# The layer norm at eight stage heads in two halves of four batches, with fewer filler matmuls ahead of four stages

**Profile.** One profiled execution on the slowest core, in us unless ns is written; L12 is line 12 of the kernel. 1 busy time (PEld: TensorE's weight loads), 2 busy tenths in 40 slices (PEclk: granted clock), 3 DMA queues, 4 the chain that ended last, 5 costly groups with the idle time before them and its releaser, 6 DMA issues. The chain is left out here.

```text
span 969.8 us, 15994 instructions
## 1 busy us (share of the span) xinstructions
PE 861.3 (89%) x6228; PEld 615.6 (63%) x6232; DVE 477.8 (49%) x1024; ACT 301.6 (31%) x479; POOL 210.8 (22%) x224
## 2 busy tenths in 40 slices
PE   5987769898999888998998999999998887898995
PEld 3765255443444777667887666666687566786774
DVE  3797694766783449334421222222225589542324
ACT  3323623334556126552111111211112332022330
POOL 0000000456879201000230000000060100243550
PEclk9998799878999999998999999999999989799998
DMA  7603126324220100004990011111031000622324
GB/s 258 211 1 107 34 64 166 98 52 98 55 52 2 56 1 1 3 3 160 392 366 6 28 39 39 35 42 33 22 87 56 10 2 2 195 92 82 106 92 136
DMA packets 63980, 79.66 MB, mean 82 GB/s; under 512 B 8787, under 2 KB 57155, under 8 KB 62627
## 3 DMA queue, kind: packets, MB, share of 16 engines
q1 hardware_dynamic: 58467, 67.55, 22.7%
q0 software_dynamic: 3408, 9.32, 2.8%
q10 hardware_dynamic: 2032, 1.77, 0.6%
HBM read 54.61 MB, written 23.61 MB: 81 GB/s over the span
## 5 line engine op out<-in xcount | busy, mean ns | idle before, releaser
L1725 PE MATMUL PS<-arena,XN 128*128 x368 | 134.0, 506 | 1.1 <-ACT XN L1798 1.1
L1677 PE MATMUL PS<-XNT,arena 128*128 128x256 f32 x448 | 104.8, 392 | 0.9 <-ACT CTX L1804 0.5
L926 DVE TENSOR_REDUCE arena<-PS 128x2 f32<-128x512 f32 x128 | 81.5, 684 | 36.7 <-PE PS L806 36.3
L1725 PEld LDWEIGHTS PS<-arena,XN 128*128 128x128 f32 x368 | 66.3, 190 | 51.7 <-issue 45.6
L1677 PEld LDWEIGHTS PS<-XNT,arena 128*128 128x128 f32 x448 | 88.0, 198 | 14.4 <-ACT CTX L1804 0.9
L1936 DVE TENSOR_TENSOR CTX<-CTX,PS 128x640 f32<-128x640 f32 (+1 forms) x46 | 26.7, 579 | 126.5 <-ACT CTX L1812 126.5
L1047 PE MATMUL PS<-ident 128*128 128x128 f32 x594 | 78.1, 292 | 10.9 <-PEq L2387 10.9
L905 ACT ACTIVATE arena<-PS 128x1024 f32<-128x1024 f32 x64 | 65.2, 1023 | 66.4 <-PE PS L828 63.8
L1047 PEld LDWEIGHTS PS<-ident 128*128 128x128 f32 x594 | 75.5, 207 | 13.4 <-issue 13.0
L764 POOL TENSOR_TENSOR arena<-arena 128x1024 f32<-128x1024 f32 x32 | 75.1, 2351 | 34.6 <-PE PS L853 33.8
L1744 PE MATMUL PS<-arena,XN 128*128 x322 | 77.5, 380 | 1.6 <-DVE XN L1940 1.6
(11 more groups left out here) (298 smaller groups left out, 1324.3 us busy)
## 6 DMA issues: line engine op xcount, KB each, us to landing
arena<-in_l2f_gate_up SPq DMA_DIRECT2D x10, 1280.0 KB, 15.9
arena<-in_l2f_down SPq DMA_DIRECT2D x10, 640.0 KB, 14.9
scr_k<-arena SPq DMA_DIRECT2D x24, 192.0 KB, 2.6
arena<-scr_k SPq DMA_DIRECT2D x8, 576.0 KB
arena<-scr_q SPq DMA_DIRECT2D x24, 192.0 KB
arena<-in_l3f_gate_up SPq DMA_DIRECT2D x10, 352.0 KB, 4.6
named_rows<-arena SPq DMA_DIRECT2D x1, 2955.5 KB, 25.8
arena<-named_rows SPq DMA_DIRECT2D x23, 128.5 KB, 2.0
```

The lines of the kernel that those rows point to most:

```text
L926: nc.vector.tensor_reduce(MX[:, b, PC * k:PC * k + PC], PS[:, (RING * (2 * b + k // HH) + k % HH) % 2, :].rearrange("p (c s) -> p c s", c=PC),
L1677: t = nc.tensor.matmul(PS[:, n % 4, half * QUARTER:(half + 1) * QUARTER], WSGU[p // 4][:, c, half * cols + starts[k]:half * cols + starts[ ...
L1725: i = nc.tensor.matmul(GU[:, lo:hi], ROWST[:, t % 2, c, :], WGU[:, bass.ds(expert[t], 1), c, lo:hi], start=(c == 0), stop=(c == DC - 1))
```

**Starting point.**

| what | value |
|---|---|
| median of three runs | 973.11 us |
| profiled execution, its own time / its span | 971.58 us / 969.8 us |
| TensorE matmul busy | 861.3 us (89% of the span) |
| VectorE busy | 477.8 us (49%) |
| GpSimd busy | 210.8 us (22%) |
| granted TensorE clock, whole span | 0.951 of full speed |
| granted clock, 146 to 152 us (head of layer 1 attention) | 1.00 |
| granted clock, 445 to 452 us (head of layer 2 feed-forward) | 0.76 |
| granted clock, 829 to 837 us (head of layer 3 feed-forward) | 0.79 |
| VectorE waiting for rstd at the eight stage heads | 14.2 us in 8 waits |
| layer 2 attention: XN written from / key projection on TensorE until | 361.97 us / 363.77 us |
| layer 3 attention: XN written from / key projection on TensorE until | 750.88 us / 756.46 us |

**Reference program.**

```python
x = x + _L0_xattn_ref(_layernorm(x, axis=-1), ctx_2048, ...)
x = x + _L0_ffn_ref(_layernorm(x, axis=-1), L0_ffn_w_fc, L0_ffn_w_proj)
x = x + _L1_xattn_ref(_layernorm(x, axis=-1), ctx_2048, ...)
x = x + _L1_ffn_ref(_layernorm(x, axis=-1), ...)
x = x + _L2_xattn_ref(_layernorm(x, axis=-1), ctx_2048, ...)
x = x + _L2_ffn_ref(_layernorm(x, axis=-1), ...)
x = x + _L3_xattn_ref(_layernorm(x, axis=-1), ctx_2048, ...)
x = x + _L3_ffn_ref(_layernorm(x, axis=-1), ...)
```

**Modification.** row_stats and normalise are replaced at all eight stage heads by layer_norm, which takes statistics and variances of batches 0 to 3, then of batches 4 to 7, and then normalises four and four. GpSimd raises each half in an instruction of its own. The fillers ahead of the layer 1 attention go from 24 to 18, of the layer 1 feed-forward from 24 to 14, and of the two mixture stages from 22 to 14 each. Those of the other stages stay. In the layer 1 attention four memsets on VectorE move from behind the statistics to ahead of them.

```diff
-def normalise(nc, T, source, target, done):
-
-    for b in range(B):
-        nc.vector.tensor_scalar(target(b), source(b), T.mv[:, b, 0:1], T.rstd[:, b:b + 1],
-                                ALU.subtract, ALU.mult).then_inc(done, 1)
+def batches_of(half):
+
+    return range(half * B // 2, (half + 1) * B // 2)
+
+
+def layer_norm(nc, dve, steps, T, target, var_ready, rstd_ready, xn_ready):
+
+    for half in range(2):
+        some = slice(half * B // 2, (half + 1) * B // 2)
+        for b in batches_of(half):
+            steps.mark(nc.vector.bn_stats(T.bn[:, b, :], T.X[:, b, :]))
+        steps.settle()
+        for b in batches_of(half):
+            steps.mark(nc.vector.bn_aggr(T.mv[:, b, :], T.bn[:, b, :]))
+        steps.settle()
+        nc.vector.tensor_scalar(T.vareps[:, some], T.mv[:, some, 1], LN_EPS, None, ALU.add).then_inc(var_ready, 1)
+    for half in range(2):
+        dve.wait_ge(rstd_ready, half + 1)
+        for b in batches_of(half):
+            nc.vector.tensor_scalar(target(b), T.X[:, b, :], T.mv[:, b, 0:1], T.rstd[:, b:b + 1],
+                                    ALU.subtract, ALU.mult).then_inc(xn_ready, 1)
+
+
+def rstd_in_halves(nc, pool, T, var_ready, rstd_ready):
+
+    for half in range(2):
+        some = slice(half * B // 2, (half + 1) * B // 2)
+        pool.wait_ge(var_ready, half + 1)
+        nc.gpsimd.tensor_tensor(T.rstd[:, some], T.vareps[:, some], T.minus_half[:, some], ALU.pow).then_inc(rstd_ready, 1)
...
@@ the pool block of each of the eight stages
-            rstd_on_pool(nc, pool, T, var_ready, rstd_ready, 1)
+            rstd_in_halves(nc, pool, T, var_ready, rstd_ready)
...
@@ the vector block of each of the eight stages
-            row_stats(nc, steps, T, lambda b: X[:, b, :], LN_EPS, var_ready)
-            dve.wait_ge(rstd_ready, 1)
-            normalise(nc, T, lambda b: X[:, b, :], lambda b: T.XN[:, b, :], xn_ready)
+            layer_norm(nc, dve, steps, T, lambda b: T.XN[:, b, :], var_ready, rstd_ready, xn_ready)
...
@@ layer 1 attention, tensor block
-            keep_busy(nc, T, 0, 24)
+            keep_busy(nc, T, 0, 18)
@@ layer 1 feed-forward, tensor block
-            keep_busy(nc, T, 7, 24)
+            keep_busy(nc, T, 7, 14)
@@ mixture stages of layers 2 and 3, tensor block
-            keep_busy(nc, T, 7, 22)
+            keep_busy(nc, T, 7, 14)
```

More of the change, by code:

```diff
@@ L89, in row_stats, with rstd_on_pool @@
     combine_stats(nc, steps, T, eps, var_ready)
-def normalise(nc, T, source, target, done):
-    for b in range(B):
-        nc.vector.tensor_scalar(target(b), source(b), T.mv[:, b, 0:1], T.rstd[:, b:b + 1],
-                                ALU.subtract, ALU.mult).then_inc(done, 1)
-def rstd_on_pool(nc, pool, T, var_ready, rstd_ready, n=1):
+def batches_of(half):
[20 more added lines that the diff above has]
+        nc.gpsimd.tensor_tensor(T.rstd[:, some], T.vareps[:, some], T.minus_half[:, some], ALU.pow).then_inc(rstd_ready, 1)
+def rstd_on_pool(nc, pool, T, var_ready, rstd_ready, n):
     pool.wait_ge(var_ready, n)
@@ L263, in _ @@
             pool.wait_ge(ident_in, 16)
-            rstd_on_pool(nc, pool, T, var_ready, rstd_ready, 1)
+            rstd_in_halves(nc, pool, T, var_ready, rstd_ready)
             nc.gpsimd.tensor_copy(T.ident16[:, :], T.ident[:, :]).then_inc(half_set, 1)
             pool.wait_ge(half_set, 2)
-            rstd_on_pool(nc, pool, T, var_ready, rstd_ready, 2)
+            rstd_on_pool(nc, pool, T, var_ready, rstd_ready, 3)
         @block.tensor
@@ L388, in _ @@
             steps.settle()
-            dve.wait_ge(rstd_ready, 2)
+            dve.wait_ge(rstd_ready, 3)
             for b in range(B):
@@ L738, in _ @@
         def _(pool):
-            rstd_on_pool(nc, pool, T, var_ready, rstd_ready)
+            rstd_in_halves(nc, pool, T, var_ready, rstd_ready)
             def max_parts(k):
@@ L1822, in _ @@
             steps = Steps(dve, step)
-            row_stats(nc, steps, T, lambda b: X[:, b, :], LN_EPS, var_ready)
-            dve.wait_ge(rstd_ready, 1)
-            normalise(nc, T, lambda b: X[:, b, :], lambda b: XROWS[:, b, :], xn_ready)
+            layer_norm(nc, dve, steps, T, lambda b: XROWS[:, b, :], var_ready, rstd_ready, xn_ready)
             dve.wait_ge(logit_mm, 1)
```

**After the run.** Run time went down by 0.87%.

| | before | after |
|---|---|---|
| median of 13 runs each | 975.77 us (965.45 to 988.32) | 963.81 us (958.16 to 969.85) |
| ratio | | 0.9913, 95% interval 0.9885 to 0.9942 |
| span of the profiled execution | 969.8 us | 959.7 us |
| granted TensorE clock over the span | 0.951 | 0.954 |

The kernel became faster by 0.87%, which is 8.5 us of 973.11. The interval reaches from 5.6 to 11.2 us.

The account below looks back on a forecast made before the run. At stage heads TensorE was taken to wait for VectorE's norm, itself idle 1.83 us for GpSimd. Six stages, 1.4 us each in layer 0, 1.2 in layer 1 and the mixtures, sum to 7.6: 973.1 to 965.5 us, range 959.5 to 971.5.

Parts of the forecast that it names:

- The chain at one head: Head of the last stage: norm in halves, last XN near 836.5 instead of 837.88 us, 1.4 us gained.
- GpSimd's power of four columns: GpSimd in the norm: four columns should take 1.18 us against 1.64 for eight.
- The first power: Last stage's head: done by about 833.3 us, hidden under the second half, which ends near 833.7.
- In four stages the gain: Layer 0 attention 1.4 us; layer 1 attention and the two mixtures 1.2 us each.
- the fillers of before would eat most of the gain: Last stage's head: the old fillers ran to 836.55 us and would have eaten most of the 1.4 us.
- 1.2 us from the layer 1 feed-forward: Head of the layer 1 feed-forward: XN is on the path, so halves give 1.2 us.
- The end of the fillers: Last stage's head: 14 fillers should end near 834.8 us, since the first ones run slow.
- the strongest way to no gain: Fewer fillers, clock rises later or falls back: router 5.77 not 3.74 us, 2 us in each of four stages, leaving 973.5.
- 1.4 us from the layer 0 feed-forward: Head of the layer 0 feed-forward: XN is on the path, so halves give 1.4 us.
- The two attentions: Layer 2 and 3 attentions: key projection ends 1.8 and 5.6 us after XN begins, so nearly no gain.
- two terms: The summed gains of 1.4 us for the layer 0 feed-forward and 1.2 us for the layer 1 feed-forward.

**Why the prediction was right, and which of its steps were not.**

**The main cause.** The kernel became faster because VectorE no longer stands idle 1.6 to 1.9 us for GpSimd's power at the stage heads where TensorE waits for the normalised batches. With the norm in halves and every filler as before, the time fell to 0.9882 of before (0.9828 to 0.9936). With the fewer fillers and the norm in one piece nothing was gained (1.0001, 0.9961 to 1.0040). The whole change measured 0.9913 (0.9885 to 0.9942), 8.5 us, where 7.6 us and 965.5 us had been forecast. What the wait accounts for directly, read at the heads, is smaller: about 4.2 us once the loss in one stage is taken off. The rest is a higher granted clock of TensorE, in part by chance.

**The chain at one head was read rightly.** The prediction had the last normalised batch 6.7 us after the head of the last stage, 1.4 us sooner than before; it came after 6.69 us. It took 1.18 us for GpSimd's power of four columns, by the one such instruction in the profile of before; the 16 new ones took 1.0 to 1.25 us. The first power is hidden under the statistics of the second half, the second under the normalising of the first half, and VectorE's wait is gone.

**In four stages the gain arrives about in full.** Counted from the head, TensorE reaches its next work on XN sooner by 1.47 us in layer 0 attention (value matmuls after 7.79 us instead of 9.26), 1.38 us in layer 1 attention (first projection after 4.77 us instead of 6.15), 1.33 us in the layer 2 mixture and 1.41 us in the layer 3 mixture (router after 8.74 us instead of 10.07 and 10.15). Together 5.6 us. In the layer 1 attention four memsets on VectorE, 0.2 us in all, moved ahead of the statistics as well; what that alone does was not run.

**Fewer fillers helped in three stages and harmed in one.** It was said that the fillers of before would eat most of the gain. With the norm in halves and every filler as before, the turns of the layer 2 mixture began 7.44 us after the head, 0.75 us later than the last XN, and the gain was lost there. In the layer 3 mixture 0.78 us of 1.41 was kept, in the layer 1 attention 0.72 of 1.38, and the layer 1 feed-forward gained 1.36 us in full (32.76 us against 34.12). So they ate all of it in one stage, about half in two, and nothing in the fourth.

**Wrong: 1.2 us from the layer 1 feed-forward.** The stage grew by 1.39 us, from 34.12 to 35.51. The end of the fillers had been worked out for the last stage alone, at about 5 us, since the first ones run slowly there; the layer 1 feed-forward had no sum of its own. Its 14 fillers took 3.36 us, at the full clock. So TensorE stood still 0.95 us before the first XN, and about 2.5 us after that pause the granted clock fell to 0.50: the matmuls behind the turns took 5.81 us instead of 3.94 and the clock of the stage was 0.90 instead of 1.00. With 24 fillers put back there alone the stage took 32.74 us at a clock of 1.00, and the kernel 960.18 us (0.9855 of before, 0.9824 to 0.9885). The prediction had named this as the strongest way to no gain, a clock that rises later or falls back with fewer fillers, and had put 2 us on each of four stages. With the norm in halves it is true of one, where it costs 2.5 to 2.8 us. Whether the pause or the smaller number of matmuls brings the clock down stays open.

The Trainium skill, "TensorE: Matmul & The Clock Gate", Part 1, says that the throttled state is the default and that activity releases it. The trace agrees in this stage: the granted clock was 1.00 through the fillers, 0.50 from 323 to 325 us, behind the pause of 0.95 us and the slowly fed turns, and 1.00 again from 331 us, after matmuls had run without a pause from 325.15 us on. In the layer 1 attention a pause of 1.89 us, with fewer fillers and the whole norm, left it at 1.00.

**Wrong: 1.4 us from the layer 0 feed-forward.** The prediction took every stage whose XN comes before its first use as one that waits for XN. In this stage VectorE takes the maximum of XN, 1.3 us sooner with halves, but TensorE turns it only behind two batches of key projections in its own program, which do not need XN. VectorE's wait for that turn grew from 1.74 to 3.06 us, and the turn comes 11.9 us after the head before and after (84.56 - 72.65 and 81.13 - 69.23). With the norm put back whole in this stage and in the layer 2 and 3 attentions, the kernel took 965.76 us (0.9886 of before, 0.9856 to 0.9917), and none of the three stages was longer than with halves (72.35, 88.56 and 84.21 us against 73.37, 88.65 and 84.26). At equal fillers, 3.36 us long in both, the layer 0 feed-forward took 72.35 us with the whole norm and 72.77 in halves. The two attentions had been forecast to give nothing, and did (0.03 and 0.02 us).

**Why the total is right all the same: in part luck.** The norm and the fillers give 5.6 us in four stages and take 1.4 in one, about 4.2 us where 7.6 had been summed. The profiles differ by 10.1 us. Most of the rest is TensorE's clock in stretches whose code the change does not touch. In layer 1 attention the stage gave 2.0 us more than its head, at a granted clock of 0.94 instead of 0.92. The last stage gave 1.8 us more than its head, 0.94 instead of 0.93. In layer 0 attention the 16 gate matmuls took 7.17 us instead of 8.86, 1.69 us. That the right total came about in part through a term which nobody had put into the sum is the weak side of this prediction.

How much of that is chance differs. The 1.69 us of the layer 0 attention are chance by the record: this stage is the same code with the fillers of before put back everywhere, and there its gate matmuls took 8.86 us again. First in that kernel, then in the changed one:

```profile
33.46 8.86 PE L341 MATMUL PS<-arena,XNT 128*128 128x256 f32 x32
```

```profile
33.57 7.17 PE L341 MATMUL PS<-arena,XNT 128*128 128x256 f32 x32
```

In the layer 1 attention, two kernels whose code is the same in this stage (the one with 24 fillers back behind it, and the one with the whole norm in three other stages) took 172.31 us at a clock of 0.94 and 187.24 us at 0.85. The gain of the last stage looks like part of the change: it took 136.8, 137.2 and 136.8 us in the three kernels with halves and 14 fillers there, 137.4 with halves and 22 fillers, 138.8 with the whole norm and 14, and 140.0 before.

Leaving the layer 1 attention out, the profiled spans order themselves by the change. Against before they are shorter by 6.7 us for the changed kernel, 4.6 us with the fillers of before, 6.3 us with the whole norm in three stages and 8.7 us with 24 fillers back in the layer 1 feed-forward, and longer by 1.5 us with fewer fillers and the whole norm. Runs at like clocks say the same: at a granted clock of 0.948 or 0.949 over the span, four runs of before (those beside the experiments) took 973.7 us in the mean and five of the changed kernel 966.9, which is 6.8 us. So some 6.7 us is an estimate of what the change gives without the scatter of that stage, and the rest of the 8.5 us is within the interval. How much of those 6.7 us beyond the heads comes with the change stays open.

The medians alone, with intervals of 3 us to either side, could not have told that two terms were too high by 1.4 and 2.6 us; the lengths of the stages in the profiles do.

**What to carry to other kernels.**

Where one engine waits for a short result of another, split the work in two so that each half's round trip runs under the other half. Before adding up such gains over many places, ask at each one what the consumer's own program has in front of the instruction that needs the result; if that is independent work, the gain can be zero there, as in three stages here. Fillers that keep TensorE's clock should not outlast the wait for the real work, nor end well ahead of it, and how long they take depends on the clock they are granted, so their number is set stage by stage: of the numbers tried here, 24 were better in the layer 1 feed-forward, where the clock was already full, and 14 in the two mixtures, where it was at half for a large part of the fillers.

**What the runs showed of the hardware.**

- In the layer 1 feed-forward, 28 filler records at the full clock and a pause of 0.95 us were followed by a low clock in both profiles of the norm in halves with 14 fillers, and with a pause of 2.47 us likewise with the norm whole. Behind 48 records and no pause the clock of the stage stayed at 1.00 in both profiles with halves; in the kernel before, with 48 records and a pause of 0.23 us, too.
- A pause alone does not tell what the clock will do. A pause of 1.89 us at the head of the layer 1 attention, behind 36 filler records, left the granted clock at 1.00 in the 17 us that followed. In the layer 2 mixture, with the norm in halves and 22 fillers, no pause between the fillers and the router matmuls was longer than 0.85 us, and the clock was 0.50 from 455 us on, while the router matmuls ran.
- The same 14 fillers took 3.36 us in the layer 1 feed-forward, 4.99 in the layer 3 mixture and 5.94 in the layer 2 mixture, in one execution. The first is 0.12 us for each of the 28 records at a granted clock of 1.00, the last 0.21 us at 0.50 until shortly before their end: the two levels of the clock (2.4 and 1.2 GHz).
- The same code in one stage, the layer 1 attention, took 172.31 us in one execution and 187.24 us in another, at granted clocks of 0.94 and 0.85. That is more than the whole change is worth.
- By the three sizes in the profiles, GpSimd's power costs an estimated 0.6 us and 0.12 to 0.16 us for each column: 0.86 us for two, 1.18 for four, 1.64 for eight. Halving it saves only 0.46 us; the gain lies in the overlap.
